# Eight selected tables instead of ten in a recommendation tower, and one-hot halves built by four comparisons with a scalar

## What was changed

Tables 13 and 19 move from the selected to the gathered ones. The last group of gathered slots in each 128 samples grows from one slot to three, so the number of groups, and of banks that they pass through, stays at five. Four buffers hold the broadcast ids instead of five. One comparison of a whole half (4 x 256 columns, both operands tensors) becomes four comparisons of 256 columns, each with one per-partition scalar. The pacing of the gathers is computed from the new counts.

```diff
--- before.py
+++ after.py
@@ -18,7 +18,7 @@
 NUM_TABLES = 26
 
 
-SELECTED = [1, 3, 5, 6, 7, 8, 9, 11, 13, 19]
+SELECTED = [1, 3, 5, 6, 7, 8, 9, 11]
 GATHERED = [f for f in range(NUM_TABLES) if f not in SELECTED]
 
 
@@ -50,7 +50,7 @@
     TABLE_PARTS = (slice(0, EVEN), slice(EVEN, VK))
     HALF = VC // 2
     HOTS = 2
-    IDS = 5
+    IDS = 4
     assert NS % IDS == 0 and NS % 2 == 0
     PARTS = ("hi", "lo")
 
@@ -181,7 +181,7 @@
                      + [picked[0:VK].rearrange("d j b -> d (j b)")[:, NS * MACRO - RAW:]])
         RAWS = len(raw_homes)
         table_raw = [home.rearrange("k (c d) -> k c d", c=VC) for home in raw_homes]
-        raw_at = [0, 1, 2, 3, 4, 5, 6, 0, 1, 2]
+        raw_at = [0, 1, 2, 3, 4, 5, 6, 0]
         raw_use = [raw_at[:j].count(raw_at[j]) for j in range(NS)]
         assert len(raw_at) == NS and 3 * RAW <= P * F and RAW == 2 * H1 == N1 * H2
         w1a_raw = h1_stage[:, 0:H1]
@@ -539,13 +539,10 @@
                 gram_products(m, 1, 1)
                 if before:
                     layer2(m - 1, 1)
-                if ahead:
-                    select(m, 8)
                 gram_products(m, 1, 2)
                 if before:
                     layer3(m - 1)
                 if ahead:
-                    select(m, 9)
                     transposes(m + 1, 0, 0)
                 gram_products(m, 1, 3)
                 if ahead:
@@ -749,13 +746,10 @@
                 gram_products(m, 1, 1)
                 if before:
                     layer2(m - 1, 1)
-                if ahead:
-                    pick(m, 8)
                 gram_products(m, 1, 2)
                 if before:
                     layer3(m - 1)
                 if ahead:
-                    pick(m, 9)
                     join(m + 1, 0)
                     transposes(m + 1, 0, 0)
                 gram_products(m, 1, 3)
@@ -810,11 +804,10 @@
                         dve.wait_ge(x_filled, x_before(0, start_use(NS - 1) + 1))
                     elif not (isinstance(m, int) and m == 0):
                         dve.wait_ge(x_filled, x_before(m - 2, x_use(m - 2, "table", NS - 1) + 1))
-                    these = slice(h * HALF, (h + 1) * HALF)
-                    dve.tensor_tensor(
-                        hot[h][:], ids_all[0:VK, j % IDS, :].unsqueeze(1).broadcast_to([VK, HALF, MACRO]),
-                        row_f[0:VK, these].unsqueeze(2).broadcast_to([VK, HALF, MACRO]),
-                        ALU.is_equal).then_inc(hot_ready, 1)
+                    for c in range(HALF):
+                        last = dve.tensor_scalar(hot[h][:, c, :], ids_all[0:VK, j % IDS, :],
+                                                 row_f[0:VK, h * HALF + c:h * HALF + c + 1], None, ALU.is_equal)
+                    last.then_inc(hot_ready, 1)
 
             def keep_dense(m):
                 dve.wait_ge(dense_hi_kept, m + 1)
@@ -882,11 +875,7 @@
                 keep_dense(m)
                 if ahead:
                     build_hot(m + 1, 7)
-                if ahead:
-                    build_hot(m + 1, 8)
                 gram_products(m, UNITS + 1)
-                if ahead:
-                    build_hot(m + 1, 9)
 
             def split_weights():
                 dve.wait_ge(weights_loaded, 16 * 6)
```

## The computation

```python
e = jnp.stack([tbl_f[ids[:, f]] for f in range(26)], axis=1)   # 2048 x 26 x 128
combined = concatenate([dense[:, None, :], e], axis=1)         # 2048 x 27 x 128
inter = einsum('bfd,bgd->bfg', combined, combined)
z = concatenate([dense, inter[:, iu, ju]], axis=1)             # 351 pairs
h = concatenate([z, dense], axis=1)                            # 607
h = maximum(h @ W_top1 + b_top1, 0)                            # 512
h = maximum(h @ W_top2 + b_top2, 0)                            # 256
y = h @ W_top3
```

## Where the time went without the edit

| | |
|---|---|
| median of three runs | 500.2 us (497.46 to 501.95) |
| profiled execution's own time | 501.96 us |
| its span | 500.2 us |
| mean granted TensorE clock | 0.935 |
| PE busy | 427.2 us (85%) |
| DVE busy | 291.8 us (58%) |
| ACT busy | 241.7 us (48%) |
| POOL busy | 295.6 us (59%) |
| chain that ended last | PE 60%, DVE 15%, issue 7%, ACT 7%, unknown 6%, DMA 4% |

### One profiled run, no edit

The page is one execution under the profiler, slowest core; times in us unless marked ns, Lnnn a source line. Parts: engine busy times, 40 slices in busy tenths (PEclk is TensorE's granted clock), DMA queues, the critical chain, the costliest instruction groups (busy, mean ns, idle before and its releaser), DMA issues.

```text
span 500.2 us, 8681 instructions
## 1 busy us (share of the span) xinstructions
PE 427.2 (85%) x3384; PEld 402.9 (81%) x3384; DVE 291.8 (58%) x445; ACT 241.7 (48%) x542; POOL 295.6 (59%) x263
## 2 busy tenths in 40 slices
PE   2766885979997999979997999889996999859967
PEld 2656785969996998879996898779896998759856
DVE  4995538763673856576565657395664667421331
ACT  3435345373336743384338634574346634563452
POOL 0888775776674566656675666647765566626000
PEclk9998899897998899989998999989997999967988
DMA  7994152213313351154214251244113141101000
GB/s 204 252 260 116 42 103 62 65 37 68 71 43 65 58 102 43 43 90 69 70 43 71 69 91 38 57 71 95 49 38 94 48 87 40 46 17 48 6 2 0
DMA packets 24608, 35.92 MB, mean 72 GB/s; under 512 B 6296, under 2 KB 18720, under 8 KB 24568
## 3 DMA queue, kind: packets, MB, share of 16 engines
q1 hardware_dynamic: 16376, 18.57, 18.8%
q0 software_dynamic: 8192, 16.79, 12.9%
HBM read 35.33 MB, written 0.01 MB: 71 GB/s over the span
## 4 chain that ended last, share of the span: by engine, by line
PE 60%; DVE 15%; issue 7%; ACT 7%; another core or an unknown queue 6%; DMA 4%; SPq 0%; ACTq 0%; DVEq 0%
PE gram_ps L407 16%; PE x_ps L388 12%; PE x_ps L389 11%; DVE hot L814 10%; PE x_ps L371 5%; PE tail_ps L448 3%; PE tail_ps L450 3%; PE tail_ps L449 3%; ACT x L603 3%; PE tail_ps L440 3%; DMA ids_all<-in_selected_ids_dram 2%; DVE pairs L793 2%; ACT pairs L603 2%; DVE gram L793 1%
## 5 line engine op out<-in xcount | busy, mean ns | idle before, releaser
L337 POOL DMA_INDIRECT rows<-in_tbl_dram,ids_sb x256 | 294.8, 1152 | 166.5 <-issue 55.9
L814 DVE TENSOR_TENSOR hot<-ids_all,row_f 125x1024 fp32r<-125x1024 int32 x160 | 190.3, 1218 | 80.3 <-DMA ids_all<-in_selected_ids_dram 34.0
L388 PE MATMUL x_ps<-hot,table_hi 125*128 125x256 f32 x640 | 173.9, 305 | 40.3 <-DVE hot L814 18.1
L388 PEld LDWEIGHTS x_ps<-hot,table_hi 125*128 125x128 f32 x640 | 129.8, 203 | 51.0 <-issue 38.2
L389 PE MATMUL x_ps<-hot,table_lo 125*128 125x256 f32 x640 | 167.4, 295 | 0.0
L389 PEld LDWEIGHTS x_ps<-hot,table_lo 125*128 125x128 f32 x640 | 130.5, 204 | 0.0
L407 PE MATMUL gram_ps<-x 128*108 128x108 f32 x1024 | 114.7, 267 | 2.2 <-issue 2.0
L407 PEld LDWEIGHTS gram_ps<-x 128*108 128x108 f32 x1024 | 108.3, 182 | 5.0 <-issue 3.9
L603 ACT ACTIVATE picked<-x_ps 128x256 f32<-128x256 f32 x80 | 30.5, 382 | 96.7 <-PE x_ps L389 56.2
L793 DVE COPY gram<-gram_ps 44x208 f32<-44x208 f32 (+1 forms) x120 | 44.3, 370 | 36.5 <-PE gram_ps L407 19.1
L603 ACT ACTIVATE gram<-gram_ps 44x208 f32<-44x208 f32 (+3 forms) x136 | 45.8, 337 | 37.1 <-PE gram_ps L407 26.3
(11 more groups left out here) (79 smaller groups left out, 353.8 us busy)
## 6 DMA issues: line engine op xcount, KB each, us to landing
ids_all<-in_selected_ids_dram SPq DMA_DIRECT2D x80, 128.0 KB
rows<-in_tbl_dram,ids_sb POOLq DMA_INDIRECT x256
x<-in_tbl_dram SPq DMA_DIRECT2D x6, 448.0 KB
stage<-in_tbl_dram SPq DMA_DIRECT2D x3, 448.0 KB
rows<-in_r_dense_features_dram SPq DMA_DIRECT2D x16, 64.0 KB
stage<-in_W_pairs_dram SPq DMA_DIRECT2D x1, 702.0 KB
stage<-in_W_dense_dram SPq DMA_DIRECT2D x2, 256.0 KB
stage<-in_W_dram SPq DMA_DIRECT2D x1, 512.0 KB
```

What stands on the lines that cost most here:

```text
L337: pool.indirect_dma_start(out=rows[t][:, slot, :], out_offset=None, in_=tables[GATHERED[slot - 1]], in_offset=bass.IndirectOffsetOnAxis(ap ...
L388: first = pe.matmul(bank, table_hi[j][:, c, :], v, start=(c == 0), stop=False)
L814: dve.tensor_tensor(hot[h][:], ids_all[0:VK, j % IDS, :].unsqueeze(1).broadcast_to([VK, HALF, MACRO]), row_f[0:VK, these].unsqueeze(2).bro ...
```

## Forecast, written ahead of the run

TensorE was taken to bound the steady part and VectorE the start. From 500 us, 23 for the tiles and 7 for the start came off and 5 for gathers went on: 475, stated as 476 us, range 466 to 490.

## On the chip

Change in run time: +9.2%.

The changed kernel took 546.6 us (median of ten runs) beside 500.9 us of the kernel before (ten runs): a ratio of 1.0924, 95% interval 1.0863 to 1.0985. It is slower by 9%, where 476 us was forecast. The ratio and its interval leave out the slower executions of either kernel, so it is not exactly the quotient of the two medians.

A forecast was written before the change was run, and what follows sets the result against it.

The forecast's parts named there:

- TensorE has 3.3 us less to do in a tile, and the tile gets 3.3 us shorter if its idle time stays: Steady tile: two selections dropped (3.8 us), four transposes added (0.5 us), so 3.3 us less if 4.2 us idle stays.
- 23 us of the sum: Steady part: 3.3 us less per tile makes 23 us less over seven tiles.
- 36 gathers need 49 to 51 us of 52, so a few come late: 3 us: Steady tile: 36 gathers need 49 to 51 us of the new 52; some late, mostly first tile: 3 us.
- the 5 us set against the gathers: Loss from gathers: 3 us for late ones, above all in the first tile, and about 2 us near the end.
- Two tables fewer take 7 us off the start: Start, paced by VectorE at 3.41 us a table: two selected tables fewer take 7 us away.
- Four comparisons of 256 columns take 1.15 us, nearly what one whole takes: A half's hot on VectorE, 1.22 us now: four comparisons of 256 columns take about 1.15 us, 0 to 5 us less.
- Near the end the gathers add 2 us: Near the end, where the chain already waits 3.79 us for a gather, one or two more cost about 2 us.
- The strongest way to the other side: Comparisons at one column per cycle, 1.65 us a half, with GpSimd late: about 502 us; slower by over 1%: 0.06.

## Looking back

### Why the prediction was wrong

The main cause is the number of gathers. The change has GpSimd issue 36 indirect gathers a macro tile instead of 32, and those four cost over 35 us, although GpSimd has room for them and their data come in time (in the steady tiles a gather is begun at least 12.8 us before its rows are used, and its last packet ends at most 8.0 us after its begin). Added alone to the kernel before, into a buffer that nobody reads, they made it 537.6 us (ratio 1.077). The changed kernel with whole comparisons has the same ratio, 1.077. With the four gathers left out of the changed kernel from the second tile on, it took 514.9 us instead of 546.6.

In the profiled runs the first result comes 13.2 us later than before, the five tiles after it take 30.2 us more, and the last two 1.5 us more.

Point by point:

- **"TensorE has 3.3 us less to do in a tile, and the tile gets 3.3 us shorter if its idle time stays."** The work did go: 395 records instead of 425 in a tile. The idle time did not stay. It rose from 4.2 to 8.2 us, and the granted clock fell from 0.97 to 0.89, so that busy time rose by 1.6 us where it should have fallen by 3.3. Busy and idle time together: 1.6 + 4.0 = 5.6 us more, from 55.16 to 60.76. This step failed, and it carried 23 us of the sum. It fails even without the other two parts: with 32 gathers from the second tile on and whole comparisons, eight selections took 509.3 us, a tile 57.1 us instead of 54.9. In eleven kernels a tile took 59.0 to 61.9 us with 36 gathers and 54.9 to 57.1 us with 32, with ten selections or with eight. TensorE was busy for 85% of the span before, yet the tile's length did not follow its work.
- **"36 gathers need 49 to 51 us of 52, so a few come late: 3 us."** This step failed too: the 5 us set against the gathers, here and near the end, stand beside 36 to 38 us measured with four more in each tile of the kernel before. GpSimd's room was made the price, and it is not: GpSimd was busy for 33.9 of 60.8 us, 44.7 us with 0.3 us between two gathers. More work on it, small fills behind each gather that made it busy for 359 us instead of 280, cost nothing (544.0 us). In the steady tiles no rows came late. The traces point elsewhere: TensorE's semaphore increments are recorded late where gathers are dense, 0.03 to 0.06 us in the mean with two gathers begun in the 5 us before and 1.2 to 2.2 us with four. Over 3 us late were 5 increments in the kernel before, 51 in the changed one, and 62 with the four gathers added alone. The others wait for those signals, and TensorE for them; at the start VectorE begins within 0.1 us of three of them.
- **"Two tables fewer take 7 us off the start."** The first result came 13.2 us later, at 167.7 us instead of 154.5. With small comparisons alone it was as late, at 167.4 us. A whole comparison had held a gather that overlapped it to 1.37 us in the mean and 1.97 us at the start; beside the small ones gathers at the start take 0.94 us and follow each other every 1.25 us. Three of TensorE's signals then came 4.4, 10.8 and 14.4 us late and VectorE stood still. The term itself is borne out only where whole comparisons stay and the four gathers are left out from the second tile on: there the first result comes 4.7 us earlier than before.
- **"Four comparisons of 256 columns take 1.15 us, nearly what one whole takes."** Right: 1.20 us of busy time a half, beside 1.19 us for a whole comparison. The change's cost of comparisons is not their own time. They cost 4.4% alone (523.4 us) and 1 to 2% beside 36 gathers. That they cost it by letting GpSimd's gathers follow closer is read from the traces and not tested by itself.
- **"Near the end the gathers add 2 us."** About right: from the sixth result to the last it took 67.2 us instead of 65.7.
- **The strongest way to the other side** was named as slow comparisons with GpSimd late, 502 us. The comparisons were not slow and GpSimd was not late; slower it was, by another cause and by 46 us instead of 2.

Ruled out by runs: four id buffers instead of five (546.1 us with eight), the bytes that gathers move (545.7 us with half the rows in each), and the waits of the pacing (571.5 us without them). What stays open is how a gather delays an increment of TensorE, whether the count that matters is that of the instructions or of their packets, and whether a wider spacing would help: the small fills made runs of gathers begin 1.33 us apart instead of 1.25, too little to tell. Open too is why eight selections were no faster than ten with 32 gathers and whole comparisons. That the late signals are the path by which the gathers cost time rests on the traces. The number of late ones does not rank the kernels: 49 over 3 us late go with 509.3 us and 51 with 546.6. Lateness summed over TensorE's recorded increments fits better, 335 to 462 us in the four kernels with 32 gathers a tile (500.9 to 523.4 us) and 572 to 657 us in the seven with 36 (537.6 to 571.5 us). That the gathers cost the time rests on runs.

The Trainium skill, VectorE: DVE Perf Modes, in the section on the TRN2 errata, warns that increments on completion at a high rate from one engine can deadlock another and should be spaced. No run here hung, the late ones are TensorE's beside GpSimd's gathers, and nothing here shows that the two are related.

### What to carry to other kernels

Price a gather on GpSimd not by GpSimd's idle time but by a run with some gathers added whose data nobody reads; here 32 more gathers over the kernel cost 38 us, over 1 us each. Where engines wait long for something "remote", compare the end of the producer's instruction with the recorded update of the semaphore before blaming either engine. And ask of each slow instruction what it has been slowing down: in these traces a comparison that held GpSimd back seems to have kept in time the signals that the same engine waited for.

### What was not expected of the hardware

- In the changed kernel an increment on a matmul was recorded up to 14.4 us after the matmul's end, with little work on any engine but GpSimd in between. Of VectorE's and ScalarE's increments, 591 in the kernel before and 526 in the changed one, none came more than 0.02 us after its instruction.
- Gathers of 64 rows take 0.90 us (median), hardly less than the 0.94 us of gathers of 128 rows, and bring as many packets (32 each).
- TensorE's granted clock dropped from 1.00 to 0.50 (from 2.4 to 1.2 GHz) at 26.4 us in the changed kernel's start, after TensorE had run dry at 25.9 us behind the first late signal, and stayed there until about 50 us; in the kernel before it was 1.00 through the first 43 us. So part of what a late signal costs is paid in the matmuls behind it, 0.21 us apart instead of 0.12.
